# Four GNN layers on one core: two edge stages take pieces of 256 edges instead of 512, and two node stages normalise one turn late

## The chip, the cores and the metric

The kernel runs on one core of a Trainium2 chip. The metric is the device time of one launch in microseconds (us). The engines are named as in the profile: PE (TensorE), PEld (its weight load), DVE (VectorE), ACT (ScalarE), POOL (GpSimd) and SP (SyncE, which here only issues DMAs). A "q" behind a name (SPq) is the engine's sequencer.

## What is computed

A graph of 3125 nodes with 160 features each (64 scalars, 32 vectors of 3) and 100000 edges, sorted by destination. Four message-passing layers follow each other; each is cut here to what the stages around the change do:

```python
x = layernorm(x + L0(x))     # messages of dst nodes, summed by src; then an outer-product update
x = layernorm(x + L1(x))     # edge-weighted messages of src nodes, mean by dst; linear update
x = layernorm(x + L2(x))     # as L0, with other weights
x = layernorm(x + L3(x))     # messages of src nodes, summed by dst; relu(linear) update

# L0 and L2, the part that the change touches
row, col = src, dst
m   = messages(x[col], edge_attr_4)                     # one row an edge
agg = segment_sum(m, row, num_segments=n)               # summed by src
# L1 and L3 end in
x_new = (y - mean(y)) / sqrt(var(y) + 1e-5)             # y = x + L(x), per node
```

## The kernel before, in words

Nodes stand in 25 tiles of 128. Edges are worked on in steps of `GE` = 512 consecutive edges (`JB` = 4 of them on each of 128 partitions) that belong to one tile of nodes; a schedule made on the chip names for each step its first edge (`erow`), its tile (`trow`) and the tile's first node (`tbase`). The loop counts are fixed at their worst case: `NI` = 220 steps of 512.

The stages run one after the other, with a barrier of all engines between them:

- preparation (`prepare_edges`): sorts the edges by source, makes the schedules; `spread_stage` makes the messages of layer 0 and writes them to `made` in HBM, in the order of the sources. It already works on pieces of 256 edges, two a step (`GF`, 208 steps), and loads its records with two DMAs a step (lines 604 to 614).
- **e0** (`collect_stage`, line 772): sums the messages of layer 0 by source. SP reads the step's first edge into a register and starts one DMA of 512 rows of 200 floats from `made` into one of `SL` = 10 slots (lines 811 to 818). DVE makes `rel` (key minus tile base, line 876) and the one-hot matrix `hot` (line 886); PE multiplies it with the rows into one PSUM bank (line 904); DVE adds the bank to `acc` at the step's tile (`add_up`, line 870). ACT loads the weights of all layers meanwhile.
- n0 (`outer_stage`), then **e1** (`edge_loop`, "conv"), then **n1** (`node_stage`, "conv").
- **e2** (`edge_loop`, "plain", line 910): the edge stage of layer 2, summed by source. SP loads six columns of each record (line 979), ACT turns the other end's node number to an integer (`far`, line 1008), POOL gathers 4 times 128 rows of `table` with indirect DMAs (line 997), ACT and DVE make the messages (lines 1034, 1111 to 1117), and DVE then does `relate` (1090), `add_up` (1084) and, in the next step, `hot` (1100). PE sums with `hot` (lines 1217 and 1222).
- n2 (`outer_stage`), **e3** (`edge_loop`, "cross"), **n3** (`node_stage`, "cross").

Nothing schedules the work but the order in which each engine's program is written, and the waits. In e0 and e2 DVE's order of a step is: `hot`, the messages (e2), `relate` of the next step, `add_up` of the step before. In `node_stage`, for each tile, PE transposes and multiplies (`turn`, `multiply`, `prepare`), and DVE makes `y`, its mean and variance, waits for ACT's square root (line 2038), and normalises (lines 2081 to 2091) before it turns to the next tile:

```python
dve.bn_aggr(mv[:, :], stats[:, :]).then_inc(var_ready, 1)
dve.wait_ge(sd_ready, t + 1)
dve.reciprocal(rstd[:, :], sd[:, :]).then_inc(rstd_ready, 1)
```

Of the kernel before, what the change touches and what calls it, by code (L numbers as in the profile page):

```python
# [23 lines left out]
NI = (E + NT * (GE - 1)) // GE  # L24
SL = 10
NJ = NI // SL
assert NI % SL == 0 and EP * EC == E
# [4 lines left out]
STEPS = {GE: 2, GF: -(-NW // P)}  # L32
ER = (NW - E // GF) * GF // P
# [140 lines left out]

def prepare_edges(net, ins, rec_dst, scheds, first, tab):
# [10 lines left out]
    with ExitStack() as kept:  # L186
        pos = {t: net.sb(f"{t}_pos", [EP, EC], F32, kept) for t in keys}
        moved_i = net.sb("moved_i", [1, 1], I32, kept)
        with net.stage() as c:
# [20 lines left out]
            for t, G, sched in scheds:  # L210
# [7 lines left out]
                plans.setdefault(t, []).append((G, H, s, sched))  # L218
            counts_ps = {t: net.ps(f"{t}_counts_ps", [P, 512], c) for t in keys}
# [29 lines left out]
            def _(sp):  # L249
# [10 lines left out]
                def schedule(t):  # L260

                    for G, H, s, sched in plans[t]:
# [8 lines left out]
                        sp.dma_start(sched[0][:, :], row[0]).then_inc(sched_loaded, 16)  # L271
                        sp.dma_start(sched[1][:, :], row[1]).then_inc(sched_loaded, 16)
                        sp.dma_start(sched[2][:, :], row[2].broadcast_to([P, H * P])).then_inc(sched_loaded, 16)
# [24 lines left out]
                sp.wait_ge(sched_loaded, 48 * len(scheds))  # L298
# [85 lines left out]
            def _(dve):  # L384
# [8 lines left out]
                def places(t, n):  # L393
# [28 lines left out]
                    for G, H, plan, _ in plans[t]:  # L422
                        windows(s, G, H, {k: v[:, :] for k, v in plan.items() if k != "dram"})

                def windows(s, G, H, w):
# [21 lines left out]
                    if G == GF:  # L447
# [324 lines left out]
def collect_stage(net, tag, rec, sched, acc, C, layers, fills):  # L772
# [4 lines left out]
    erow, trow, tbase = sched  # L777
    with net.stage() as c:
        recs = net.sb(f"{tag}_recs", [P, SL, JB, BW], F32, c)
# [30 lines left out]
        def _(sp):  # L810
            def load(j, u):
# [46 lines left out]
        def _(dve):  # L858
            dve.memset(acc[:, :, :], 0.0).then_inc(acc_zero, 1)
            dve.wait_ge(acc_zero, 1)  # L860

            def add_up(j, u):

                i = SL * j + u
                t = dve.value_load(trow[0:1, bass.ds(i, 1)], min_val=0, max_val=NT)
                dve.wait_ge(agg_done, i + 1)
                if has(j, u, -1):
                    dve.wait_ge(acc_added, i)
                to = acc[:, bass.ds(t, 1), :].rearrange("p a b -> p (a b)")[:, 0:C]
                dve.tensor_tensor(to, to, agg_ps[u % 2][:, 0:C], ALU.add).then_inc(acc_added, 1)  # L870

            def relate(j, u):

                i = SL * j + u
                dve.wait_ge(rec_loaded[u], 16 * j + 16)
                dve.tensor_scalar(rel[:, u % 2, :], recs[:, u, :, 1], tbase[:, bass.ds(i, 1)], None, ALU.subtract)\
                    .then_inc(rel_ready, 1)

            def body(j, u):
# [3 lines left out]
                if has(j, u, -2):  # L883
# [10 lines left out]
            add_up(NJ - 1, SL - 1)  # L894

        @block.tensor
        def _(pe):
            def body(j, u):
                i, m = SL * j + u, u % 2
                pe.wait_ge(hot_ready, i + 1)  # L900
                if has(j, u, -2):
                    pe.wait_ge(acc_added, i - 1)
                for q in range(JB):
                    last = pe.matmul(agg_ps[m][:, 0:C], hot[:, m, q, :], recs[:, u, q, AW:AW + C], start=(q == 0),  # L904
                                     stop=(q == JB - 1))
# [4 lines left out]
def edge_loop(net, tag, kind, rec, sched, table, acc, C, key=0):  # L910
# [5 lines left out]
    erow, trow, tbase = sched  # L916
    MC = {"plain": C - D, "conv": C, "cross": C}[kind]
    dist, vec = {"plain": (5, 2), "conv": (2, 3), "cross": (2, 3)}[kind]
    with net.stage() as c:
        recs = net.sb(f"{tag}_recs", [P, SL, JB, W], F32, c)  # L920
# [6 lines left out]
        agg_ps = [net.ps(f"{tag}_agg_ps{s}", [P, 512], c) for s in range(2)]  # L927
# [45 lines left out]
        def _(sp):  # L973
            def load(j, u):
                i = SL * j + u
                if has(j, u, -SL):
                    sp.wait_ge(agg_done, i - SL + 1)
                e = sp.value_load(erow[0:1, bass.ds(i, 1)], min_val=0, max_val=E)
                sp.dma_start(recs[:, u, :, :], rec[bass.ds(e, GE), 0:W].rearrange("(p j) w -> p j w", j=JB))\
                    .then_inc(rec_loaded[u], 16)  # L980
# [22 lines left out]
        def _(act):  # L1003
            AHEAD = 2

            def convert(j, u):
                act.wait_ge(rec_loaded[u], 16 * j + 16)
# [62 lines left out]
        def _(dve):  # L1070
# [3 lines left out]
            dve.wait_ge(acc_zero, 1)  # L1074

            def add_up(j, u):

                i = SL * j + u
                t = dve.value_load(trow[0:1, bass.ds(i, 1)], min_val=0, max_val=NT)
                dve.wait_ge(agg_done, i + 1)  # L1080
                if has(j, u, -1):
                    dve.wait_ge(acc_added, i)
                to = acc[:, bass.ds(t, 1), :].rearrange("p a b -> p (a b)")[:, 0:C]
                dve.tensor_tensor(to, to, agg_ps[u % 2][:, 0:C], ALU.add).then_inc(acc_added, 1)  # L1084

# [1185 lines left out]
```

## Time and profile before

| | |
|---|---|
| Median of 3 runs | 6918.79 us (6917.27 to 6943.16) |
| The profiled execution's own time | 6887.79 us |
| Its span | 6886.0 us |
| Busy: PE, DVE, POOL, ACT | 76%, 72%, 52%, 28% |
| Mean granted TensorE clock | 0.89 |

The span is the time from the first to the last instruction of the profiled execution. The shares are means over stages with different limits; a stage has to be read by itself. Durations in the text are of this one execution.

### The profile page before, as it was taken

Reading aid. Unit: us, or ns where it says so; the run is one execution under the profiler, and the core shown is the slowest. Engines: PE = TensorE matmul, PEld = TensorE weight load, DVE = VectorE, ACT = ScalarE, POOL = GpSimd, SP = SyncE. Lnnn points to the kernel's source line nnn. Section 1 sums busy time; section 2 is a strip of 40 time slices with the busy share of each in tenths; the row PEclk is TensorE's granted clock in tenths of the full one; section 3 lists DMA queues with packets and bytes.
Section 4 is the critical chain, followed back from the end, with each engine's and each line's share of the span. In section 5 each row is a group of like instructions: output and inputs, shape, how many; then the busy total and the mean of one; then the engine's idle time right before and its main releaser. Section 6 shows DMA issues by size and latency. Waiting matters only on the chain. (4 is left out here: it accounts for less than half of the span.)

```text
span 6886.0 us, 107196 instructions
## 1 busy us (share of the span) xinstructions
PE 5204.4 (76%) x23276; PEld 3137.1 (46%) x23277; DVE 4925.0 (72%) x11158; ACT 1960.8 (28%) x6698; POOL 3575.3 (52%) x3482
## 2 busy tenths in 40 slices
PE   5177777769899888888877777777799856666666
PEld 4033333359555455555555555555455433333335
DVE  9777777767677789999944555555477787887884
ACT  2132222200111233333322222222111144444443
POOL 0177777710000177777724777777100077777771
PEclk9998888889999899999967888898899978888886
DMA  2344444479333233333342333334433222222234
GB/s 66 93 142 137 135 135 135 135 238 299 121 106 109 77 86 87 88 87 86 86 54 62 77 76 76 76 76 73 83 113 118 90 78 75 77 80 76 79 78 60
DMA packets 680302, 693.36 MB, mean 101 GB/s; under 512 B 343397, under 2 KB 589907, under 8 KB 680047
## 3 DMA queue, kind: packets, MB, share of 16 engines
q0 software_dynamic: 166656, 344.94, 19.0%
q1 hardware_dynamic: 427094, 286.00, 14.2%
q10 hardware_dynamic: 86438, 61.09, 3.7%
q8 instruction: 48, 0.79, 0.0%
q14 instruction: 66, 0.54, 0.0%
HBM read 555.46 MB, written 113.95 MB: 97 GB/s over the span
## 5 line engine op out<-in xcount | busy, mean ns | idle before, releaser
L997 POOL DMA_INDIRECT e_rows<-table,e_far x2640 | 2726.9, 1033 | 2612.9 <-ACT e_far L1008 1812.7
L1228 PE MATMUL e_agg_ps<-e_msg,e_hot 128*128 128x385 f32 (+1 forms) x3520 | 1439.3, 558 | 553.5 <-DVE e_msg L1137 470.2
L1228 PEld LDWEIGHTS e_agg_ps<-e_msg,e_hot 128*128 128x128 f32 x3520 | 719.9, 215 | 1178.1 <-issue 892.9
L765 POOL DMA_INDIRECT made<-sp_made,sp_place x832 | 846.8, 1018 | 562.0 <-DVE sp_made L736 317.9
L625 PE MATMUL sp_row_ps<-tab,sp_hotT 128*128 x1664 | 779.7, 624 | 335.7 <-DVE sp_hotT L708 335.4
L1222 PE MATMUL e_agg_ps<-e_msg,e_hot 128*128 128x288 f32 x1760 | 680.2, 473 | 177.6 <-DVE e_msg L1117 177.2
L625 PEld LDWEIGHTS sp_row_ps<-tab,sp_hotT 128*128 128x128 f32 x1664 | 351.8, 220 | 762.9 <-issue 762.9
L1217 PE MATMUL e_agg_ps<-e_rows,e_hot 128*128 128x160 f32 x1760 | 446.8, 340 | 142.8 <-DMA e_rows<-table,e_far 126.4
L1034 ACT ACTIVATE e_msg<-e_rows,e_recs 128x160 f32<-128x160 f32 x880 | 304.8, 416 | 865.1 <-DMA e_rows<-table,e_far 865.1
L1122 DVE TENSOR_TENSOR e_prod<-e_rows,e_recs 128x384 f32<-128x384 f32 x660 | 402.1, 665 | 204.0 <-DMA e_rows<-table,e_far 203.1
L1217 PEld LDWEIGHTS e_agg_ps<-e_rows,e_hot 128*128 128x128 f32 x1760 | 373.1, 219 | 315.1 <-issue 176.0
L1111 DVE TENSOR_TENSOR e_prod<-e_rows,e_recs 128x384 f32<-128x384 f32 x220 | 123.0, 559 | 545.8 <-DMA e_rows<-table,e_far 545.8
L1038 ACT ACTIVATE e_msg<-e_rows,e_recs 128x64 f32<-128x64 f32 x880 | 296.5, 337 | 725.2 <-DMA e_rows<-table,e_far 721.4
L1036 ACT ACTIVATE e_scaled<-e_rows,e_recs 128x160 f32<-128x160 f32 x880 | 304.6, 416 | 686.0 <-DMA e_rows<-table,e_far 686.0
L1100 DVE TENSOR_TENSOR e_hot<-ramp,e_rel 128x512 f32<-128x512 f32 x660 | 453.1, 686 | 0.6
L1222 PEld LDWEIGHTS e_agg_ps<-e_msg,e_hot 128*128 128x128 f32 x1760 | 330.1, 219 | 224.8 <-ACT e_msg L1034 223.8
L1084 DVE TENSOR_TENSOR acc<-acc,e_agg_ps 128x385 f32 (+2 forms) x660 | 379.5, 575 | 61.2 <-issue 16.4
L1727 DVE TENSOR_TENSOR n_even<-n_xrep,n_arep 128x2048 f32<-128x2048 f32 x104 | 238.1, 2290 | 207.5 <-PE n_us_ps L1412 153.6
L1039 ACT ACTIVATE e_msg<-e_rows,e_recs 128x96 f32<-128x96 f32 x880 | 359.4, 408 | 0.0
L904 PE MATMUL e_agg_ps<-e_recs,e_hot 128*128 128x192 f32 x1760 | 308.1, 334 | 59.7 <-DVE e_hot L886 57.4
L904 PEld LDWEIGHTS e_agg_ps<-e_recs,e_hot 128*128 128x128 f32 x1760 | 282.5, 189 | 85.8 <-DVE e_hot L886 75.1
L665 ACT ACTIVATE sp_by_dist<-sp_row_ps,sp_recs 128x160 f32<-128x160 f32 x832 | 268.2, 390 | 180.9 <-PE sp_row_ps L625 171.2
(343 smaller groups left out, 7932.5 us busy)
## 6 DMA issues: line engine op xcount, KB each, us to landing
e_recs<-made SPq DMA_DIRECT2D x220, 400.0 KB
n_xrep<-n_flat SPq DMA_DIRECT2D x520, 128.0 KB
sp_keyb<-dst_row ACTq DMA_DIRECT2D x416, 128.0 KB
e_rows<-table,e_far POOLq DMA_INDIRECT x2640
n_arep<-n_flat SPq DMA_DIRECT2D x260, 128.0 KB
e_recs<-rec_dst SPq DMA_DIRECT2D x440, 46.0 KB
made<-sp_made,sp_place POOLq DMA_INDIRECT x832
sp_recs<-rec_dst SPq DMA_DIRECT2D x416, 23.0 KB
```

The lines of the kernel that those rows point to most:

```text
L625: last = pe.matmul(row_ps[pair(u, h)][:, n, 0:FW], hotT[:, u % SK, 2 * h + n, :], tab[:, bass.ds(t, 1), :].rearrange("p a f -> p (a f)"), ...
L765: pool.indirect_dma_start(made, bass.IndirectOffsetOnAxis(ap=place[:, u, q:q + 1], axis=0), to[:, u % SO, q, :], None).then_inc(stored[u % ...
L904: last = pe.matmul(agg_ps[m][:, 0:C], hot[:, m, q, :], recs[:, u, q, AW:AW + C], start=(q == 0), stop=(q == JB - 1))
L997: pool.indirect_dma_start(rows[:, u, q, :], None, table[0:NT * P, :], bass.IndirectOffsetOnAxis(ap=far[:, u, q:q + 1], axis=0))\
L1034: last = act.activation(msg[:, u % 2, q, 0:D], rows[:, u, q, 0:D], ACT.Copy, scale=by)
L1039: last = act.activation(msg[:, u % 2, q, VD:4 * VD].rearrange("p (k f) -> p k f", k=3)[:, :, 0:V0], rows[:, u, q, S0:D].rearrange("p (f k) ...
L1084: dve.tensor_tensor(to, to, agg_ps[u % 2][:, 0:C], ALU.add).then_inc(acc_added, 1)
L1100: dve.tensor_tensor(hot[:, m, :, :], net.ramp[:, :].unsqueeze(1).broadcast_to([P, JB, P]), rel[:, m, :].unsqueeze(2).broadcast_to([P, JB, ...
L1122: last = dve.tensor_tensor(prod[:, b, :, :].rearrange("p j (k f) -> p j k f", k=3), vk, e3[:, :, b:b + 1].unsqueeze(3).broadcast_to([P, JB ...
L1217: pe.matmul(agg_ps[m][:, 0:D], hot[:, m, q, :], rows[:, u, q, 0:D], start=(q == 0), stop=False, skip_group_check=True)
L1222: last = pe.matmul(agg_ps[m][:, D:C], hot[:, m, q, :], msg[:, m, q, :], start=False, stop=(q == JB - 1), skip_group_check=True)
L1228: last = pe.matmul(agg_ps[m][:, 0:C], hot[:, m, q, :], msg[:, m, q, 0:C], start=(q == 0), stop=(q == JB - 1))
```

## The change

The source-sorted stages e0 and e2 get a schedule in pieces of `GF` = 256 edges, two pieces a step. Each piece belongs to one tile of its own, so a step may span two tiles. There are `NW` = 416 pieces at worst, 208 steps. Per step SP now issues two loads of half the size, PE's four column groups go to two PSUM banks (two each), and DVE adds twice, with one register load of the tile for each. The number of slots is `SLF` = 8. The fine schedule by source stays in HBM and is loaded at the start of e0 and again at the start of e2, by three DMAs that the stage waits for; the old one lay in SBUF throughout. e1 and e3 keep steps of 512 edges and 10 slots.

In `node_stage` DVE's loop is cut in two: `residual` of a tile, then `norm` of the tile before; ACT takes the square root of a tile ahead of the copies for a later tile (`turned`) instead of behind them.

```diff
+SLF = 8
 def collect_stage(net, tag, rec, sched, acc, C, layers, fills, fine=False):
+    SL, NI, W2 = (SLF, NS, WB) if fine else (SLOTS, STEPS_GE, 1)
+    NJ, JW, GW = NI // SL, JB // W2, GE // W2
...
-        agg_ps = [net.ps(f"{tag}_agg_ps{s}", [P, 512], c) for s in range(2)]
+        agg_ps = [[net.ps(f"{tag}_agg_ps{s}{w}", [P, 512], c) for w in range(W2)] for s in range(2)]
...
+            if reload:
+                load_schedule(sp, sched, [d.rearrange("(o n) -> o n", o=1) for d in net.steps_in_dram[reload]],
+                              sched_here)
+                sp.wait_ge(sched_here, 48)
...
-                e = sp.value_load(erow[0:1, bass.ds(i, 1)], min_val=0, max_val=E)
-                sp.dma_start(recs[:, u, :, :], rec[bass.ds(e, GE), 0:BW].rearrange("(p j) w -> p j w", j=JB))\
-                    .then_inc(rec_loaded[u], 16)
+                for w in range(W2):
+                    e = sp.value_load(erow[0:1, bass.ds(W2 * i + w, 1)], min_val=0, max_val=TOTAL - GW)
+                    sp.dma_start(recs[:, u, w * JW:(w + 1) * JW, :],
+                                 rec[bass.ds(e, GW), 0:BW].rearrange("(p j) w -> p j w", j=JW))\
+                        .then_inc(rec_loaded[u], 16)
...
+                if W2 > 1 and has(j, u, -1):
+                    add_up(j + (u - 1) // SL, (u - 1) % SL)
                 if has(j, u, 1):
                     relate(j + (u + 1) // SL, (u + 1) % SL)
                 if has(j, u, -1):
-                    add_up(j + (u - 1) // SL, (u - 1) % SL)
+                    add_up(j + (u - 1) // SL, (u - 1) % SL, W2 - 1)
```

`edge_loop` is changed in the same way. In `node_stage`:

```diff
@@ scalar
-                ahead(turned, j, u, 2)
                 act.wait_ge(var_ready, t + 1)
-                act.activation(sd[:, :], mv[:, 1:2], ACT.Sqrt, bias=net.eps[:, 0:1]).then_inc(sd_ready, 1)
+                if has(j, u, -2):
+                    act.wait_ge(rstd_ready, t - 1)
+                act.activation(sd[:, u:u + 1], mv[:, u, 1:2], ACT.Sqrt, bias=net.eps[:, 0:1]).then_inc(sd_ready, 1)
+                ahead(turned, j, u, 2)
@@ vector
-                dve.bn_aggr(mv[:, :], stats[:, :]).then_inc(var_ready, 1)
+                dve.bn_aggr(mv[:, u, :], stats[:, :]).then_inc(var_ready, 1)
+
+            def norm(j, u):
+                t = 2 * j + u
+                ys = y[:, u, :]
                 dve.wait_ge(sd_ready, t + 1)
...
+            def body(j, u):
+                residual(j, u)
+                if has(j, u, -1):
+                    norm(*prev(j, u))
```

The program's order at three places. On SP, in the loop of e0, one step of before (L815 reads the first edge, L816 is the DMA):

```order
L815 ISA
L815 TENSOR_LOAD src_erow
L815 ISA x2
L816 ISA
L816 DMA e_recs<-made 128x800
L814 REGISTER_ALU
```

and one step of the change:

```order
L837 ISA
L837 TENSOR_LOAD e_erow
L837 ISA x2
L838 ISA
L838 DMA e_recs<-made 128x400
L837 ISA
L837 TENSOR_LOAD e_erow
L837 ISA x2
L838 ISA
L838 DMA e_recs<-made 128x400
L835 REGISTER_ALU
```

Each step has two register loads and two DMAs in a row where it had one. On DVE, in the loop of e2, from the last of a step's messages to the next step's `hot`, before:

```order
L1117 TENSOR_REDUCE e_msg<-e_prod 128x4x32
L1090 ISA
L1090 TENSOR_SCALAR e_rel<-e_recs,src_tbase 128x4
L1079 REGISTER_ALU
L1079 TENSOR_LOAD src_trow
L1079 ISA x2
L1084 ISA
L1084 TENSOR_TENSOR acc<-acc,e_agg_ps 128x448
L1099 REGISTER_ALU
L1100 TENSOR_TENSOR e_hot<-ramp,e_rel 128x512
```

and in the change:

```order
L1175 TENSOR_REDUCE e_msg<-e_prod 128x4x32
L1130 ISA
L1130 TENSOR_LOAD e_trow
L1130 ISA x2
L1136 ISA
L1136 TENSOR_TENSOR acc<-acc,e_agg_ps 128x448
L1146 ISA
L1146 TENSOR_TENSOR e_rel<-e_recs,e_tbase 128x4
...
L1136 TENSOR_TENSOR acc<-acc,e_agg_ps 128x448
L1157 REGISTER_ALU
L1158 TENSOR_TENSOR e_hot<-ramp,e_rel 128x512
```

One addition now stands ahead of `relate` and one behind it (with a register load of its own), so `hot` comes later by one addition and part of a register load. On ACT, in the loop of n3, one tile before (L2018 and L2019 are the relu, L1986 the copies of `turned`, L2038 the square root):

```order
L2018 ACTIVATE n_a_nat<-n_lin_ps 128x64
L2019 ACTIVATE n_a_nat<-n_lin_ps 128x3x32
L2006 REGISTER_ALU
L1986 ACTIVATE n_aggT<-n_aggT_ps 96x128
L1986 ACTIVATE n_vecT<-n_vecT_ps 96x384
L2038 ACTIVATE n_sd<-n_mv,eps 128x1
```

and in the change:

```order
L2079 ACTIVATE n_a_nat<-n_lin_ps 128x64
L2080 ACTIVATE n_a_nat<-n_lin_ps 128x3x32
L2100 ACTIVATE n_sd<-n_mv,eps 128x1
L2067 REGISTER_ALU
L2047 ACTIVATE n_aggT<-n_aggT_ps 96x128
L2047 ACTIVATE n_vecT<-n_vecT_ps 96x384
```

The square root moved from behind the two copies to ahead of them.

## Rows read from the trace of the kernel before

**Rows 1.** Busy time by stretch: e0, then e2; columns in the first line.
```profile
core 0: us, PE busy (x) PEld busy (x) DVE busy (x) ACT busy (x) POOL busy (x), PEclk, DMA share, GB/s
1425.00:1751.00 326.00, 308.11 (x1760) 282.49 (x1760) 252.95 (x661) 15.63 (x37) 0.00 (x0) 0.97 0.90 289
3682.00:4886.00 1204.00, 884.67 (x3520) 664.85 (x3520) 637.10 (x1321) 326.70 (x1100) 902.53 (x880) 0.88 0.35 74
```

**Rows 2.** Groups of instructions in e0: busy us, mean ns | idle before, releasers.
```profile
L886 DVE TENSOR_TENSOR e_hot<-ramp,e_rel 128x512 f32<-128x512 f32 x220 | 150.7, 685 | 4.4 <-issue 4.4
L870 DVE TENSOR_TENSOR acc<-acc,e_agg_ps 128x192 f32 x220 | 78.0, 354 | 64.5 <-PE e_agg_ps L904 56.0 <-issue 8.3
```

**Rows 3.** SP's own waits: engine line, waited for, us in total, times, longest.
```profile
SPq L815 <- PE e_agg_ps L904: 27.4, 107, 4.7
```

**Rows 4.** Line 816, SP's DMAs of e0: ns min/median/max, first and last start us.
```profile
L816 SPq DMA_DIRECT2D e_recs<-made x220: 332/333/837, 1426.4 to 1736.7; - x110
```

**Rows 5.** Timeline of SP at the start of e0, ten loads that wait for nothing.
```profile
1426.44 10.65 SPq L816 DMA_DIRECT2D e_recs<-made  x10
```

**Rows 6.** Timeline of SP in the spread stage's loop, the two loads of one step.
```profile
569.59 1.50 SPq L612 DMA_DIRECT2D sp_recs<-rec_dst  x2
```

**Rows 7.** DMA issues: KB each, median us to landing.
```profile
table<-n_trow SPq DMA_DIRECT2D x26, 192.0 KB, 2.0
```

**Rows 8.** POOL's gathers in e2: the group, then line 997 there by first and last start.
```profile
L997 POOL DMA_INDIRECT e_rows<-table,e_far x880 | 902.5, 1026 | 448.4 <-issue 261.7 <-ACT e_far L1008 182.7 <-PE e_agg_ps L1222 4.0
...
L997 POOL DMA_INDIRECT e_rows<-table,e_far x880: 942/947/1469, 3686.3 to 4865.2; - x176
```

**Rows 9.** Timeline of POOL in e2, somewhat over one step.
```profile
4404.34 0.95 POOL L997 DMA_INDIRECT e_rows<-table,e_far  x1 [0.30 <-issue]
...
4408.09 1.29 POOL L997 DMA_INDIRECT e_rows<-table,e_far  x1 [0.30 <-issue]
4409.69 0.95 POOL L997 DMA_INDIRECT e_rows<-table,e_far  x1 [0.30 <-issue]
```

**Rows 10.** Timeline of DVE in the same step of e2.
```profile
4405.73 0.56 DVE L1111 TENSOR_TENSOR e_prod<-e_rows,e_recs 128x384 f32<-128x384 f32 x1 [2.51 <-DMA e_rows<-table,e_far]
...
4407.13 0.22 DVE L1090 TENSOR_SCALAR e_rel<-e_recs,src_tbase 128x4 f32<-128x4 f32 x1
4407.35 0.62 DVE L1084 TENSOR_TENSOR acc<-acc,e_agg_ps 128x448 f32 x1
4407.88 0.68 DVE L1100 TENSOR_TENSOR e_hot<-ramp,e_rel 128x512 f32<-128x512 f32 x1
```

**Rows 11.** Timeline of DVE and POOL in one step of e1.
```profile
3000.18 0.54 DVE L1084 TENSOR_TENSOR acc<-acc,e_agg_ps 128x385 f32 x1
3000.23 0.94 POOL L997 DMA_INDIRECT e_rows<-table,e_far  x1 [0.30 <-issue]
...
3000.64 0.67 DVE L1100 TENSOR_TENSOR e_hot<-ramp,e_rel 128x512 f32<-128x512 f32 x1
3001.47 0.94 POOL L997 DMA_INDIRECT e_rows<-table,e_far  x1 [0.30 <-issue]
```

**Rows 12.** POOL's gathers in e1, as a group.
```profile
L997 POOL DMA_INDIRECT e_rows<-table,e_far x880 | 852.2, 968 | 1243.2 <-ACT e_far L1008 975.2 <-issue 265.2 <-PE e_agg_ps L1228 2.7
```

**Rows 13.** Waits in n1: engine, operation, waited for, us in total, times, longest.
```profile
DVE n_rstd L2081 <- ACT n_sd L2038: 78.6, 25, 5.7
...
PE n_next_ps L1934 <- ACT n_nT L1986: 19.0, 25, 0.8
```

**Rows 14.** Timeline of ACT in n1, one tile.
```profile
3603.23 0.29 ACT L2038 ACTIVATE n_sd<-n_mv,eps 128x1 f32<-128x1 f32 x1
3604.06 0.64 ACT L1986 ACTIVATE n_nT<-n_nT_ps 64x128 f32<-64x128 f32 x2 [0.54 <-PE n_nT_ps L1918]
```

**Rows 15.** Timeline of ACT and PE in n3, one tile.
```profile
6834.18 0.27 ACT L1986 ACTIVATE n_aggT<-n_aggT_ps 96x128 f32<-96x128 f32 x1 [0.68 <-PE n_vecT_ps L1918]
...
6834.88 0.47 PE L1956 MATMUL n_lin_ps<-n_w_both,n_aggT 96*128 96x64 f32 x1 [0.74 <-ACT n_vecT L1986]
```

More of the change, by code:

```diff
@@ L22 @@
 GE = JB * P
[L24 to L27, printed above, removed]
+STEPS_GE = (E + NT * (GE - 1)) // GE
+SLOTS = 10
+assert STEPS_GE % SLOTS == 0 and EP * EC == E
 GF = 2 * P
@@ L32 @@
 STEPS = {GE: 2, GF: -(-NW // P)}
+SLF = 8
+assert NS % SLF == 0 and SLF % 2 == 0
 ER = (NW - E // GF) * GF // P
@@ L297, in _ @@
                 schedule("dst")
-                sp.wait_ge(sched_loaded, 48 * len(scheds))
+                sp.wait_ge(sched_loaded, 48 * sum(sched is not None for _, _, sched in scheds))
                 for s in range(2):
@@ L891, in body @@
                 if has(j, u, -1):
-                    add_up(j + (u - 1) // SL, (u - 1) % SL)
+                    add_up(j + (u - 1) // SL, (u - 1) % SL, W2 - 1)
             steps(dve, body)
-            add_up(NJ - 1, SL - 1)
+            for w in range(W2):
+                add_up(NJ - 1, SL - 1, w)
         @block.tensor
@@ L901, in body, with edge_loop @@
                 if has(j, u, -2):
[L902 removed]
+                    pe.wait_ge(acc_added, W2 * (i - 1))
                 for q in range(JB):
[L904 to L905 removed]
+                    last = pe.matmul(agg_ps[m][q // JW][:, 0:C], hot[:, m, q, :], recs[:, u, q, AW:AW + C], start=(q % JW == 0),
+                                     stop=(q % JW == JW - 1))
                 last.then_inc(agg_done, 1)
             steps(pe, body)
[L910 removed]
+def edge_loop(net, tag, kind, rec, sched, table, acc, C, key=0, fine=False):
     nc = net.nc
     W = AW if key else rec.shape[1]
[L916 removed]
+    reload = sched if fine else None
+    SL, NI, W2 = (SLF, NS, WB) if fine else (SLOTS, STEPS_GE, 1)
+    NJ, JW, GW = NI // SL, JB // W2, GE // W2
     MC = {"plain": C - D, "conv": C, "cross": C}[kind]
@@ L926, in edge_loop @@
         prod = net.sb(f"{tag}_prod", [P, 3, JB, VD], F32, c)
-        agg_ps = [net.ps(f"{tag}_agg_ps{s}", [P, 512], c) for s in range(2)]
+        agg_ps = [[net.ps(f"{tag}_agg_ps{s}{w}", [P, 512], c) for w in range(W2)] for s in range(2)]
         if kind == "conv":
@@ L973, in _ @@
         def _(sp):
+            if reload:
+                load_schedule(sp, sched, [d.rearrange("(o n) -> o n", o=1) for d in net.steps_in_dram[reload]],
+                              sched_here)
+                sp.wait_ge(sched_here, 48)
             def load(j, u):
@@ L1157, in body @@
                                       e3.unsqueeze(3).broadcast_to([P, JB, 3, S0]), ALU.mult).then_inc(dve_msgs, 1)
+                if W2 > 1 and has(j, u, -1):
+                    add_up(j + (u - 1) // SL, (u - 1) % SL)
                 if has(j, u, 1):
@@ L1160, in body @@
                 if has(j, u, -1):
-                    add_up(j + (u - 1) // SL, (u - 1) % SL)
+                    add_up(j + (u - 1) // SL, (u - 1) % SL, W2 - 1)
             steps(dve, body)
-            add_up(NJ - 1, SL - 1)
+            for w in range(W2):
+                add_up(NJ - 1, SL - 1, w)
         @block.tensor
@@ L1216, in body @@
                     for q in range(JB):
-                        pe.matmul(agg_ps[m][:, 0:D], hot[:, m, q, :], rows[:, u, q, 0:D], start=(q == 0),
+                        pe.matmul(agg_ps[m][q // JW][:, 0:D], hot[:, m, q, :], rows[:, u, q, 0:D], start=(q % JW == 0),
                                   stop=False, skip_group_check=True)
@@ L1221, in body @@
                             pe.wait_ge(dve_msgs, i + 1)
-                        last = pe.matmul(agg_ps[m][:, D:C], hot[:, m, q, :], msg[:, m, q, :], start=False,
-                                         stop=(q == JB - 1), skip_group_check=True)
+                        last = pe.matmul(agg_ps[m][q // JW][:, D:C], hot[:, m, q, :], msg[:, m, q, :], start=False,
+                                         stop=(q % JW == JW - 1), skip_group_check=True)
                 else:
@@ L1227, in body @@
                     for q in range(JB):
-                        last = pe.matmul(agg_ps[m][:, 0:C], hot[:, m, q, :], msg[:, m, q, 0:C], start=(q == 0),
-                                         stop=(q == JB - 1))
+                        last = pe.matmul(agg_ps[m][q // JW][:, 0:C], hot[:, m, q, :], msg[:, m, q, 0:C], start=(q % JW == 0),
+                                         stop=(q % JW == JW - 1))
                 last.then_inc(agg_done, 1)
@@ L2049, in _, with residual @@
             START = 3 if kind == "conv" else 0
-            def body(j, u):
+            def residual(j, u):
                 t = 2 * j + u
@@ L2061, in body @@
                 ys, lin = y[:, u, :], lin_ps[u]
+                if has(j, u, -2):
+                    dve.wait_ge(x_new, t - 1)
                 if kind == "conv":
@@ L2103, in _ @@
             tiles(dve, body)
+            norm(NJT, 0)
 def gnn_kernel(nc, ins, out):
```

125 lines of the change are left out of this document (81 added, 44 removed).

## The prediction

> **What bounds the kernel now.** I read the busy time by stretch first, because the shares of the whole span mix stages with different limits; then, for the two changed edge stages, the groups of instructions, the waits of the queue that loads them, and the timeline of one step.
>
> In e0 PE is busy for 308.11 of 326.00 us at a granted clock of 0.97 [rows 1], which is 308.11 / 220 = 1.40 us a step, and PE is what the stage waits for. But SP stands close behind. Its 220 loads start between 1426.4 and 1736.7 [rows 4], and in all of that time it waits for PE only 27.4 us [rows 3]. So a load keeps SP itself for (310.3 - 27.4) / 219 = 1.29 us, although the DMA instruction is 0.333 us of it [rows 4]; the rest is the register load and the address. The profile counts none of that as busy, and no view but the waits of the queue and these start times shows it.
>
> In e2 the reader should look at POOL. Between its first and last gather (3686.3 to 4865.2, and 0.95 for the last [rows 8]) lie 1179.8 us, or 5.36 a step, and POOL has hardly a pause there but the 0.30 us behind each gather. DVE and ACT wait for the rows that POOL's gathers bring: DVE's first product of a step had 2.51 us of idle time, ended by the gather [rows 10]. Four gathers at the median (0.947 + 0.30) would be 4.99. The missing 0.35 is the fourth gather, which took 1.29 [rows 9]: DVE's `hot` ran from 4407.88 for 0.68 us [rows 10] and was under way when that gather began at 4408.09. In e1 the other two cases stand next to each other [rows 11]: an addition from PSUM was under way when a gather began at 3000.23, and a `hot` began inside it at 3000.64; both that gather and the next took 0.94.
>
> **The change part by part.** The sum is made against the profiled execution of 6887.79 us; the median of the runs, 6918.79, is 31 above it, and I carry the difference over to that median. About 0.5%, 35 us, is what a measurement can tell from no change.
>
> *e0, SP.* 416 loads take the place of 220. The first of a step still waits and closes the loop: 1.29 us as above. The second has no wait. In the spread stage, which has this pair already, the two DMAs of a step last 1.50 us from the start of one to the end of the other [rows 6], so the second comes 1.50 - 0.33 = 1.17 after the first. The mean is 1.23, a step 2.46 us. That is above PE's 1.40. It is also above DVE's step, which becomes 0.685 + 2 x 0.354 [rows 2] + 0.22 = 1.61 us with two register loads beside it. So SP becomes the bound: 416 x 1.23 = 512 us. Ahead of it stands the new load of the schedule, three issues and a landing (a DMA of SP of 192 KB lands in 2.0 us [rows 7]): about 4 us, an estimate. Behind it stands one step of the others, 2.0 + 0.22 + 0.69 + 1.40 + 0.71 = 5 us. Together 521 us against 1750 - 1426 = 324 now: **+197**. Below: the ten loads that wait for nothing [rows 5] give (10.65 - 0.33) / 9 = 1.15 a load, 478 + 9 = 487, +163. Above: 1.29 for every load gives 537 + 9 = 546, +222. The twelve steps saved and the even filling of the steps are in these numbers; they save PE and DVE work that no longer bounds. Eight slots in place of ten cost nothing where SP is late.
>
> *e2, number of steps.* POOL's gathers go from 880 to 832. At today's 5.36 a step that is 12 x 5.36 = -64.
>
> *e2, where `hot` lies.* DVE's second addition (0.62 [rows 10]) and part of its register load stand ahead of the next `hot`. `hot` starts 2.15 us after the step's rows are there (4407.88 - 4405.73) and would now start some 2.7 to 3.0 after. The fourth gather, not delayed, starts 4408.09 - 4405.73 = 2.36 after the rows, the next step's first one 1.25 later, at 3.61. So `hot` would begin inside the fourth gather and end at 3.4 to 3.7, about when the next begins, as in e1 [rows 11], and POOL would lose its 0.35. The step cannot be shorter than 4.99; e1, whose `hot` lies so, has a mean gather of 0.968 [rows 12], 4 x 1.27 = 5.08. I take 5.08: 208 x 5.08 = 1057 against 1180, -123 with the steps saved. The reload of the schedule stands ahead of the first gather: +4. Together **-119**. Bounds: -60 (`hot` still in the way, 208 x 5.36), and -138 + 4 = -134 (4.99 in each step). The additions themselves read PSUM and did not hold a gather up [rows 11]. DVE has the time: it idles 2.51 us a step [rows 10]. SP's second load of a step costs nothing here, since 2.5 us of SP fit into 5.
>
> The Trainium skill, in "SBUF — State Buffer" under "Who interferes with whom", says that VectorE and GpSimd share one pair of ports as an exclusive lock which the one that starts first keeps for its whole instruction, and that a VectorE instruction with at most one SBUF input does not contend. The second half agrees with the addition in [rows 11]. By the first half `hot` and the gathers would exclude each other wherever they meet, which is the first rival below.
>
> *The node stages.* In n1 DVE waits 78.6 us for ACT's square root [rows 13], and this wait goes. But DVE is not what PE waits for there: PE waits for ACT's copies of the transposed result (19.0 us [rows 13]), and that copy came after 0.54 us of idle time that PE's transposes ended [rows 14], not the square root of 0.29 ahead of it. In n3 the loop is PE, then ACT's two copies, then PE (0.74 us of idle PE), and the copy itself had 0.68 us of idle time, ended by PE [rows 15]; the square root fits into that gap in the new order and was outside the loop in the old one. So I cost the reordering at **0**. If the tail's extra `norm` shows, it is one or two us.
>
> *The preparation.* Its schedule by source becomes the fine one, a few instructions on small tiles, and three loads fall away: +1.
>
> Sum: 197 - 119 + 0 + 1 = +79, so 6918.79 + 79 = **6998 us**.
>
> **The rivals.**
>
> 1. *`hot` meets POOL in its new place as well.* POOL is at work nearly all of the step, so by an exclusive lock a shifted `hot` only changes which gather is late, and e2's step stays at 5.36. For: `hot`'s end at 3.4 to 3.7 lies close to the next gather's start at 3.61. Against: e1's `hot` met a gather and neither was longer. e2 gives -60 and the time is 6918.8 + 197 - 60 + 1 = 7057.
> 2. *PE's clock falls in e0.* PE would idle for 1.06 of 2.46 us. If its clock goes from 0.97 (the 2.4 GHz level) to the lower level for the whole stage, a step of PE takes 2.80 and bounds: 208 x 2.80 + 9 = 591, +267, and the time is 7068. Against: e2's PE is busy 885 of 1204 us and still has 0.88 [rows 1].
> 3. *Not slower: SP hides the second load.* If the register load of the second piece ran while the first DMA is being written, a pair would cost SP 1.29 + 0.33 = 1.62, and DVE with its waits would be about as long. e0 takes 208 x 1.65 + 9 = 352, +28; with e2 the sum is -90 and the time 6829. It decides as soon as a pair costs under 1.9 us (208 x 1.9 + 9 = 404, +80). Against: the pair in the spread stage does not overlap [rows 6].
> 4. *The node stages do gain.* If the wait for the square root is what keeps the loops apart, PE's 19.0 us in n1 [rows 13] and 25 x 0.74 in n3 go: -37, and the time is 6961.
>
> **How the numbers follow.** The forecast has 0.57: the SP pair rests on two independent rows, the shift of `hot` on a phase that I know to about 0.2 us. Rival 1 has 0.22, rival 2 0.06, rival 3 0.04, rival 4 0.07; 0.04 is left for what I don't see. The forecast's own bounds are 6918.8 + 163 - 134 + 1 = 6949 and 6918.8 + 222 - 60 + 1 = 7082; the range of 6938 to 7085 takes in these, rivals 1, 2 and 4, and leaves out rival 3 and the rest. Faster by over 0.5% is rival 3 alone, 0.04. Within 0.5% needs e0 at its lower bound and e2 at its best, or rival 4 with part of that: 0.09. Slower has 0.87.
>
> **What would show it.** In e0: the stage near 520 us, SP's wait for PE near zero, PE and DVE with idle time that the loads end, pairs of loads 2.4 to 2.5 us apart. In e2: gathers at 0.95 in all four places, and POOL from first to last gather near 1057 us. In n1 and n3: the same length to 2 us, with DVE's wait for ACT gone. The forecast is wrong if e0 is under 450 us (the pair costs less than 2.1 us), if the fourth gather is still 1.29 or another has become as long, or if a node stage is shorter by 10 us.

## The result

The change is slower: 7007.89 us median of 4 runs (7002.33 to 7017.04) against 6920.61 us (4 runs), a ratio of 1.0125 with an interval of 1.011 to 1.0139, that is +87 us where +79 was forecast (6998 us). The profiled executions lie 7003.93 - 6887.79 = 116 us apart; the one of before was 33 us below its median. Medians of the kernel before were between 6896 and 6921 us from chip to chip, so the experiments below are compared by ratios with runs of before on their own chip. The profiled execution of `e2_hot_early` ran at a granted clock of 0.717, against about 0.90 elsewhere, and took 7129.1 us: its time is left out of the ratios, what its trace shows stands in parentheses in the table, and from it only POOL and DVE in e2 are read.

Busy time in three stretches of the changed kernel (columns in the first line): e0, e2, and e3, whose code the change leaves alone.

```profile
core 0: us, PE busy (x) PEld busy (x) DVE busy (x) ACT busy (x) POOL busy (x), PEclk, DMA share, GB/s
1421.30:1946.60 525.30, 331.05 (x1664) 270.72 (x1664) 312.06 (x833) 15.54 (x37) 0.00 (x0) 0.97 0.65 171
3889.50:4977.70 1088.20, 754.84 (x3328) 553.57 (x3328) 719.55 (x1457) 308.86 (x1040) 803.43 (x832) 0.96 0.36 78
5602.90:6896.60 1293.70, 804.77 (x1760) 397.61 (x1760) 1021.60 (x2641) 532.43 (x1980) 988.33 (x880) 0.83 0.35 75
```

Against [rows 1], e0 is 200 us longer and e2 115 us shorter. PE's clock in e0 is where it was (0.97), although PE is busy for 331 of 525 us now and was for 308 of 326.

SP's DMAs of e0 by line, where [rows 4] had 220 (ns min/median/max, first and last start):

```profile
L838 SPq DMA_DIRECT2D e_recs<-made x416: 332/333/367, 1426.2 to 1938.2; - x139
```

All of SP's waits in the stage, where [rows 3] had 27.4 us of waiting for PE:

```profile
SPq L85 <- PEq L85: 7.4, 1, 7.4
SPq L837 <- DMA e_tbase<-src_steps: 3.0, 1, 3.0
SPq L88 <- PEq L88: 1.0, 2, 0.5
```

The 416 loads start over 1938.2 - 1426.2 = 512.0 us, 1.234 us each, and not one of them waited for PE. SP is busy to the end with its own instructions. Two groups of DVE in e0:

```profile
L896 DVE TENSOR_TENSOR acc<-acc,e_agg_ps 128x192 f32 x416 | 147.2, 354 | 166.1 <-issue 144.4 <-PE e_agg_ps L939 4.2 <-DVE acc L896 4.0
L906 DVE TENSOR_TENSOR e_rel<-e_recs,e_tbase 128x4 f32<-128x4 f32 x208 | 33.3, 160 | 38.5 <-DMA e_recs<-made 35.4
```

DVE's timeline over one step of it:

```profile
1700.21 0.35 DVE L896 TENSOR_TENSOR acc<-acc,e_agg_ps 128x192 f32 x1 [0.69 <-issue]
1700.48 0.69 DVE L918 TENSOR_TENSOR e_hot<-ramp,e_rel 128x512 f32<-128x512 f32 x1
1701.24 0.35 DVE L896 TENSOR_TENSOR acc<-acc,e_agg_ps 128x192 f32 x1
1701.71 0.16 DVE L906 TENSOR_TENSOR e_rel<-e_recs,e_tbase 128x4 f32<-128x4 f32 x1
1702.57 0.35 DVE L896 TENSOR_TENSOR acc<-acc,e_agg_ps 128x192 f32 x1 [0.69 <-issue]
```

Here stands what the forecast did not have. If SP alone bounded the stage, DVE would wait for a load in every step, 0.85 us each time by the forecast's numbers (2.46 - 1.61). The profile shows a wait in 97 of 208 steps and 35.4 us in all. The step shown, 1700.21 to 1702.57, takes 2.36 us and has none. Of it 0.69 us is "issue" ahead of the second add, while the queue of DVE fetches the tile number ("issue" is time in which the engine waits for nothing that the profile shows). Waits under 0.15 us are not shown: `relate` starts 0.47 us after the first add here, and 0.27 us in `e0_two_queues` below, where no load is late, so up to 0.2 us of this step may be one. DVE's own step is then 2.2 to 2.4 us, close to SP's 2.47.

POOL's gathers in e2 as a group, and then the line by first and last start, against [rows 8]:

```profile
L1046 POOL DMA_INDIRECT e_rows<-table,e_far x832 | 803.4, 966 | 433.6 <-issue 230.0 <-ACT e_far L1057 181.3 <-PE e_agg_ps L1283 22.2
```

```profile
L1046 POOL DMA_INDIRECT e_rows<-table,e_far x832: 940/946/1455, 3899.0 to 4955.2; - x167
```

The timeline of POOL, then of DVE, in one step of e2 (parts of both), against [rows 9, 10]:

```profile
4405.77 0.95 POOL L1046 DMA_INDIRECT e_rows<-table,e_far  x1 [0.30 <-issue]
4407.03 0.94 POOL L1046 DMA_INDIRECT e_rows<-table,e_far  x1 [0.31 <-issue]
```

```profile
4403.41 0.56 DVE L1169 TENSOR_TENSOR e_prod<-e_rows,e_recs 128x384 f32<-128x384 f32 x1 [1.26 <-DMA e_rows<-table,e_far]
...
4405.89 0.62 DVE L1136 TENSOR_TENSOR acc<-acc,e_agg_ps 128x448 f32 x1 [0.30 <-issue]
4406.43 0.68 DVE L1158 TENSOR_TENSOR e_hot<-ramp,e_rel 128x512 f32<-128x512 f32 x1
```

From first to last gather are 4955.2 + 0.95 - 3899.0 = 1057.1 us, 5.08 a step. Here `hot` starts 3.02 us after the rows are there, 0.66 us inside a gather, and is over 0.08 us into the next, which is not longer for it.

In n1 the wait for the square root [rows 13] is gone and another stands in its place (waits of n1):

```profile
DVE n_alpha L2131 <- PE n_lin_ps L2019: 84.7, 25, 7.2
ACT n_aggT L2047 <- PE n_vecT_ps L1979: 52.9, 25, 14.6
...
PE n_next_ps L1995 <- ACT n_nT L2047: 19.0, 25, 0.8
```

### The profile page after: what moved, and what is told of

Same layout as the page of the kernel before. It is cut to its first block and busy times, and to the rows that moved or that the text cites. A ratio compares the mean times of both kernels' runs of the same rounds, so it can differ in the third digit from the quotient of the medians.

```text
span 7001.9 us, 111690 instructions
## 1 busy us (share of the span) xinstructions
PE 5098.1 (73%) x22988; PEld 3013.7 (43%) x22989; DVE 5063.2 (72%) x11474; ACT 1941.7 (28%) x6638; POOL 3484.8 (50%) x3434
## 5 line engine op out<-in xcount | busy, mean ns | idle before, releaser
L1046 POOL DMA_INDIRECT e_rows<-table,e_far x2592 | 2642.4, 1019 | 2820.6 <-ACT e_far L1057 2036.3
L1289 PEld LDWEIGHTS e_agg_ps<-e_msg,e_hot 128*128 128x128 f32 x3520 | 721.9, 216 | 1198.2 <-issue 916.4
L1283 PE MATMUL e_agg_ps<-e_msg,e_hot 128*128 128x288 f32 x1664 | 576.1, 429 | 199.4 <-DVE e_msg L1175 197.0
L1136 DVE TENSOR_TENSOR acc<-acc,e_agg_ps 128x448 f32 (+2 forms) x856 | 500.7, 585 | 121.3 <-issue 73.9
L939 PE MATMUL e_agg_ps<-e_recs,e_hot 128*128 128x192 f32 x1664 | 331.0, 342 | 236.2 <-DVE e_hot L918 236.1
L1083 ACT ACTIVATE e_msg<-e_rows,e_recs 128x160 f32<-128x160 f32 x832 | 288.1, 416 | 759.6 <-DMA e_rows<-table,e_far 759.6
L1278 PE MATMUL e_agg_ps<-e_rows,e_hot 128*128 128x160 f32 x1664 | 388.9, 316 | 134.7 <-DMA e_rows<-table,e_far 134.7
L1278 PEld LDWEIGHTS e_agg_ps<-e_rows,e_hot 128*128 128x128 f32 x1664 | 311.7, 197 | 292.0 <-issue 197.4
L1283 PEld LDWEIGHTS e_agg_ps<-e_msg,e_hot 128*128 128x128 f32 x1664 | 276.4, 197 | 243.0 <-ACT e_msg L1083 241.6
```

What stands on the lines that cost most here:

```text
L939: last = pe.matmul(agg_ps[m][q // JW][:, 0:C], hot[:, m, q, :], recs[:, u, q, AW:AW + C], start=(q % JW == 0), stop=(q % JW == JW - 1))
L1046: pool.indirect_dma_start(rows[:, u, q, :], None, table[0:NT * P, :], bass.IndirectOffsetOnAxis(ap=far[:, u, q:q + 1], axis=0))\
L1136: dve.tensor_tensor(to, to, agg_ps[u % 2][w][:, 0:C], ALU.add).then_inc(acc_added, 1)
L1278: pe.matmul(agg_ps[m][q // JW][:, 0:D], hot[:, m, q, :], rows[:, u, q, 0:D], start=(q % JW == 0), stop=False, skip_group_check=True)
L1283: last = pe.matmul(agg_ps[m][q // JW][:, D:C], hot[:, m, q, :], msg[:, m, q, :], start=False, stop=(q % JW == JW - 1), skip_group_check=True)
L1289: last = pe.matmul(agg_ps[m][q // JW][:, 0:C], hot[:, m, q, :], msg[:, m, q, 0:C], start=(q % JW == 0), stop=(q % JW == JW - 1))
```

## The experiments

Stage lengths are those between the barriers in each kernel's trace. They are good to about 1 us. "Long" are gathers of POOL that took over 1.05 us, counted in e2 (of 880, or 832 in pieces of 256) and in e3 (of 880).

| kernel | ratio (interval) | e0 us | e2 us | long in e2 | e3 us | long in e3 |
|---|---|---|---|---|---|---|
| before | 1 | 325 | 1203 | 197 | 1269 | 347 |
| changed | 1.0125 (1.011 to 1.0139) | 525 | 1087 | 53 | 1293 | 437 |
| e0_only | 1.0279 (1.0258 to 1.03) | 524 | 1196 | 181 | 1276 | 353 |
| e2_only | 0.9851 (0.9831 to 0.987) | 328 | 1084 | 44 | 1284 | 383 |
| nodes_only | 0.9989 (0.9976 to 1.0001) | 325 | 1194 | 181 | 1276 | 370 |
| e0_two_queues | 1.007 (1.0048 to 1.0092) | 471 | 1083 | 45 | 1274 | 360 |
| e0_two_queues_one_tile | 0.9893 (0.9866 to 0.9921) | 359 | 1086 | 39 | 1283 | 409 |
| e0_two_adds | 1.024 (1.0219 to 1.0261) | 483 | 1199 | 192 | 1282 | 382 |
| e0_split_two_addresses | 1.0398 (1.0373 to 1.0423) | 599 | 1198 | 183 | 1279 | 378 |
| e0_halves_two_addresses | 1.0298 (1.0267 to 1.0329) | 532 | 1204 | 188 | 1282 | 397 |
| e0_halves_one_address | 1.0113 (1.0084 to 1.0142) | 402 | 1196 | 180 | 1273 | 378 |
| e2_hot_early | 0.9938 (0.9917 to 0.9958) | (394) | (1143) | (179) | (1276) | (347) |
| e2_hot_late | 0.9918 (0.9896 to 0.9939) | 326 | 1135 | 6 | 1274 | 346 |
| e2_and_nodes | 0.9841 (0.9817 to 0.9866) | 327 | 1084 | 41 | 1260 | 314 |

### One part of the change at a time

`e0_only` and `e2_only` make both schedules by source and give each stage its own; the node stages are those of before:

```diff
-    by_dst = schedule("dst", GE)
+    by_src, by_dst = schedule("src", GE), schedule("dst", GE)
...
-    collect_stage(net, "e0", made, ("src", GF), ..., fine=True)
+    collect_stage(net, "e0", made, by_src, ...)
```

(this is `e2_only`; `e0_only` does it to e2 instead).

> Only the summing stage e0 works in pieces of 256 edges, two a step; the second edge stage e2 keeps its pieces of 512 and the node stages their old normalisation. Both theories below put the whole loss here: about 7120 us, 200 over the kernel before, with e0 at 525 us (325 before) and e2 at 1203. If part of e0's loss were given back by something else of the change (the schedule that is left out of the preparation, a later stage that starts better), it would be 7020 to 7100.

> Only the second edge stage e2 works in pieces of 256 edges; e0 and the node stages are those of before. My theory: e2 takes 1088 us as in the changed kernel (1203 before), the rest stays, so 6920 - 115 = about 6805 us. Rival: part of e2's gain hangs on what e0 does (the schedule that e0 no longer holds in SBUF, the state in which it leaves the engines), then 6830 to 6890.

> The kernel before with the new node stages alone (square root and reciprocal one turn late). My theory: the turns are set by ScalarE, so nothing moves: 6920 within 4 us, n1 at 152 to 154 us and n3 at 105. Rival: the earlier squares free VectorE and PE and both stages together give back 20 us or more: 6900 or less.

The parts add up: +2.79% of 6920 is +193 us, -1.49% is -103 and the node stages' -0.11% is -8, together +82 where the change has +87. e2's gain does not hang on e0: the stage takes 1084 us without the other parts and 1087 with them, although `e2_only` as a whole gains 103 us and not the 115 that were expected. The node stages' interval just reaches 1; n1 and n3 have the lengths that were expected, and the rival's 20 us are excluded.

### What bounds e0

Three questions: is it SP, is it DVE, and what part of a load costs SP its time. In `e0_two_queues` the second load of a step goes to POOL's queue, with a semaphore of its own:

```diff
+        @block.gpsimd
+        def _(pool):
+            pool.wait_ge(sched_here, 48)
...
+                    e = pool.value_load(erow[0:1, bass.ds(W2 * i + w, 1)], ...)
+                    pool.dma_start(recs[:, u, w * JW:(w + 1) * JW, :], ...).then_inc(rec_loaded_2[u], 16)
```

> The changed kernel, but the second load of each step in e0 is issued by GpSimd, which is idle there, instead of SyncE. Theory A (the prediction's: SyncE's two loads a step are the bound, and behind it PE's 1.56 us of matmuls a step and VectorE's busy 1.5 us): a step falls to 1.6 to 1.75 us, e0 to 345 to 375 us, the kernel to 6830 to 6860. Theory B (VectorE's own issue is just as long: in the trace of the changed kernel it takes 2.36 us from one step's first add to the next without a wait for a transfer, two register loads of 0.64 us each among it): a step stays at 2.2 to 2.4 us, e0 at 465 to 505 us, the kernel at 6950 to 6990.

e0 took 471 us, as theory B had it. SP now has time, and DVE never waits for a load (SP's wait for PE, then the group of DVE's adds):

```profile
SPq L838 <- PE e_agg_ps L956: 190.8, 200, 3.2
```

```profile
L912 DVE TENSOR_TENSOR acc<-acc,e_agg_ps 128x192 f32 x416 | 147.4, 354 | 161.2 <-issue 132.7 <-DVE acc L912 11.8 <-PE e_agg_ps L956 3.0
```

So relieving SP gives back only 525 - 471 = 54 of the 200 us. `e0_two_adds` goes the other way: the kernel before with two adds and two register loads a step on DVE. Both adds stand behind `relate` there; in the change one stands ahead of it.

```diff
-                t = dve.value_load(trow[0:1, bass.ds(i, 1)], min_val=0, max_val=NT)
+                for w in range(2):
+                    t = dve.value_load(trow[0:1, bass.ds(i, 1)], min_val=0, max_val=NT)
...
+                    dve.tensor_tensor(to, to, agg_ps[u % 2][:, w * C // 2:(w + 1) * C // 2], ALU.add)
```

> The kernel before, with one load of 512 edges a step in e0, but the step's add made as two adds of half the columns, each with a register load of its own, as the changed kernel has two. SyncE's work stays as before. Theory (VectorE's own issue of two register loads is nearly as long as SyncE's two loads): a step takes 2.1 to 2.3 us, e0 465 to 510 us, the kernel 140 to 185 us slower than before. Rival (the second register load hides behind hot's 0.68 us, SyncE alone made e0 longer): e0 at 325 to 390 us, the kernel 0 to 65 us slower.

With one load a step on SP, e0 is 483 us: DVE alone makes it 158 us longer. SP now waits for PE, 187.1 us in all, and the group of DVE's adds is:

```profile
L872 DVE TENSOR_TENSOR acc<-acc,e_agg_ps 128x96 f32 x440 | 111.9, 254 | 186.4 <-DVE acc L872 131.1 <-issue 52.3 <-PE e_agg_ps L906 2.8
```

The profile puts the 131.1 us down to the first add of the step. In the step at 1700.69 us that add was over at 1700.95, while the queue's second fetch ran to 1701.30; the second add began at 1701.54. So it is the fetch that the second add waits for. `e0_two_queues_one_tile` then takes DVE's second register load away from the kernel with two queues and leaves both adds; it leaves out the second piece's tile number and adds that piece to the first one's tile:

```diff
-                t = dve.value_load(trow[0:1, bass.ds(W2 * i + w, 1)], min_val=0, max_val=NT)
+                if w == 0:
+                    tile_of[0] = dve.value_load(trow[0:1, bass.ds(W2 * i, 1)], min_val=0, max_val=NT)
+                t = tile_of[0]
```

> The changed kernel with GpSimd issuing the second load of e0, and VectorE fetching one tile number a step in e0, which both adds use (the second piece is so added to the first piece's tile: the output is not the reference's). Theory (VectorE's two register loads of 0.64 us set the step of 2.26 us once SyncE is relieved): a step takes 2.26 - 0.64 = 1.62 us, e0 345 to 380 us, the kernel 55 to 90 us faster than before. Rival (it is the chain of adds and semaphores on VectorE, not the register loads): e0 440 to 470 us, the kernel 10 to 40 us slower than before.

It took 359 us. The adds are as many and as long; their "issue" has fallen from 132.7 to 8.4 us, and PE is what they wait for now. The 416 half loads are all there too, so the transfers themselves do not bound the stage at 471 or 525 us:

```profile
L916 DVE TENSOR_TENSOR acc<-acc,e_agg_ps 128x192 f32 x416 | 147.2, 354 | 56.8 <-PE e_agg_ps L960 48.0 <-issue 8.4
```

One register load of DVE in each step was worth (471 - 359) / 208 = 0.54 us, or somewhat more, since PE holds the stage up now. The other side is SP by itself: the kernel before with two loads a step, first cut by partitions, then by the four edges of a partition.

```diff
-                e = sp.value_load(...)
-                sp.dma_start(recs[:, u, :, :], rec[bass.ds(e, GE), 0:BW].rearrange(...))
+                for w in range(2):
+                    e = sp.value_load(...)
+                    sp.dma_start(recs[64 * w:64 * w + 64, u, :, :], rec[...].rearrange(...)[64 * w:64 * w + 64])
```

```diff
+                    sp.dma_start(recs[:, u, 2 * w:2 * w + 2, :], rec[...].rearrange(...)[:, 2 * w:2 * w + 2, :])
```

> The kernel before, but each load of e0 made as two loads of half the partitions, each with a register load of its own (of the same address). VectorE and PE do what they did before. Theory (two loads with two register loads cost SyncE 2.4 us a step by themselves): e0 at 220 x 2.45 = 540 us (520 to 555), the kernel 195 to 230 us slower than before. Rival (in the changed kernel SyncE's loads were slow because they followed VectorE's step; by themselves they are quicker): e0 at 330 to 480 us.

> The kernel before, but each load of e0 made as two loads of two of the four edges of every partition (128 partitions and 3200 bytes each, the form of the changed kernel), each with a register load of its own. The earlier split by partitions gave 599 us for e0, over its 555, and its trace showed SyncE's transfer instruction at 0.50 us where that of the changed kernel takes 0.33. Theory (the form of the transfer made that difference, and SyncE's two loads by themselves set 2.4 us a step): e0 at 220 x 2.45 = 540 us (525 to 560), the kernel 200 to 235 us slower. Rival (two loads cost SyncE 2.7 us whatever their form): e0 at 590 to 605 us. Second rival (SyncE followed VectorE): under 480 us.

> The same two loads a step, but both from the one address that a single register load fetches. Theory (the register load with its checks is the larger part of a load's 1.2 us, the transfer instruction 0.33 us with 0.1 us around it): a step of SyncE takes 1.29 + 0.43 = 1.72 us, e0 365 to 395 us, the kernel 40 to 70 us slower than before. Rival (the transfer instruction itself holds SyncE, whoever makes the address): 525 to 560 us.

The first missed: 599 us, 44 over its range. (A load of the changed kernel is 128 partitions of 1600 bytes, not 3200 as the second expectation says; the cut by partitions has 64 of 3200.) The cut by partitions makes SP's transfer instruction itself longer, 0.477 us (0.50 in that expectation) against 0.333. The line of SP's DMAs in the three kernels, in the order above:

```profile
L817 SPq DMA_DIRECT2D e_recs<-made x440: 477/477/627, 1424.0 to 2015.0; - x147
```

```profile
L817 SPq DMA_DIRECT2D e_recs<-made x440: 332/333/467, 1430.8 to 1955.8; - x147
```

```profile
L817 SPq DMA_DIRECT2D e_recs<-made x440: 332/333/1226, 1421.9 to 1815.8; - x147
```

SP waits for PE 0.5 us or less in each of them, so these are SP's own steps. With the form of the changed kernel, two register loads and two DMAs take (1955.8 - 1430.8) / 439 x 2 = 2.39 us a step, and e0 is 532 us, in its range: SP alone, with nothing else changed, costs 207 us. With one register load the step is (1815.8 - 1421.9) / 439 x 2 = 1.79 us. This is over what was expected (1.72), and e0's 402 us is 7 over its range; the kernel's +1.13%, 78 us, is 8 over. A register load with its address so costs SP 0.60 us, and a DMA behind it 1.79 - 1.29 = 0.50, the 0.33 of the instruction and 0.17 around it.

So the 200 us have two causes that do not add: either alone would cost 158 (DVE) or 207 us (SP), and the longer hides the other.

### What e2 gains from

`e2_hot_early` is `e2_only` with the next step's `hot` between `relate` and the second add:

```diff
                     relate(j + (u + 1) // SL, (u + 1) % SL)
+                    if W2 > 1:
+                        make_hot(j + (u + 1) // SL, (u + 1) % SL)
                 if has(j, u, -1):
                     add_up(j + (u - 1) // SL, (u - 1) % SL, W2 - 1)
```

> The kernel with only e2 in pieces of 256 edges, but with the next step's hot put between relate and the second add instead of behind it, so that it starts about 0.1 us ahead of a gather's start instead of 0.6 us ahead of the next one's. Theory (a hot that is under way when a gather starts holds that gather): one gather of each step takes 1.29 us or more again in place of 0.95, 208 x 0.34 = 72 us at least, e2 at 1150 to 1175 us, the kernel 30 to 55 us faster than before. Rival (the gain comes from the 12 steps fewer and the smaller pieces; where hot lies does not matter): e2 stays at 1084 to 1090 us, the kernel 100 to 115 us faster than before.

`e2_hot_late` is the kernel before with one instruction more:

```diff
+                if tag == "e2":
+                    dve.tensor_copy(spare[:, :], agg_ps[u % 2][:, 0:C])
                 dve.tensor_tensor(to, to, agg_ps[u % 2][:, 0:C], ALU.add).then_inc(acc_added, 1)
```

> The kernel before, with pieces of 512 edges, and one more VectorE instruction in each step of e2: a copy of the step's PSUM tile to SBUF that nobody reads, ahead of the add, so that hot starts 0.5 us later. Theory (where hot lies against the gathers decides): all four gathers take 0.95 us, 220 x 0.34 = 76 us less, e2 at 1120 to 1135 us, the kernel faster by 65 to 85 us though it does more. Rival (the pieces decide, the place of hot does not): e2 at 1195 to 1210 us, or longer by up to 220 x 0.6 = 130 us if VectorE's extra work lies on the path.

The first is -0.62%, -43 us, as the theory had it; its one traced e2, 1143 us, is 7 below the range. A gather that starts with `hot` under way is long again (timeline of POOL, then of DVE, in one step):

```profile
4406.18 0.95 POOL L1046 DMA_INDIRECT e_rows<-table,e_far  x1 [0.30 <-issue]
4407.43 1.33 POOL L1046 DMA_INDIRECT e_rows<-table,e_far  x1 [0.30 <-issue]
```

```profile
4407.26 0.69 DVE L1156 TENSOR_TENSOR e_hot<-ramp,e_rel 128x512 f32<-128x512 f32 x1
```

The second does more work on DVE and is 0.82% faster, 57 us (8 under what was expected). `hot` begins 0.19 us inside a gather, and the mean of all 880 gathers is that of the undisturbed ones. Its timeline of POOL and of DVE, and then the groups of both lines:

```profile
4405.96 0.95 POOL L999 DMA_INDIRECT e_rows<-table,e_far  x1 [0.30 <-issue]
```

```profile
4406.15 0.68 DVE L1104 TENSOR_TENSOR e_hot<-ramp,e_rel 128x512 f32<-128x512 f32 x1
```

```profile
L999 POOL DMA_INDIRECT e_rows<-table,e_far x880 | 833.7, 947 | 451.6 <-issue 235.5 <-ACT e_far L1010 186.0 <-PE e_agg_ps L1226 30.2
...
L1104 DVE TENSOR_TENSOR e_hot<-ramp,e_rel 128x512 f32<-128x512 f32 x220 | 150.7, 685 | 0.1
```

The gathers' own time is the gain: from the kernel before [rows 8] POOL is busy for 902.5 - 833.7 = 69 us less and the stage is 67 us shorter, while POOL's idle time is what it was (448.4, now 451.6 us). PE's granted clock in e2 rose as well, from 0.88 to 0.98 (0.96 in the changed kernel), but the gathers waited for PE only 4.0 us before, and 30.2 us here.

How much longer a gather becomes goes by what is left of `hot` when it starts. In the kernel before, 117 gathers began with 0.4 to 0.5 us left, 0.455 in the mean, and took 0.329 us more than the undisturbed 0.946; 19 began with 0.6 to 0.7 left, 0.625 in the mean, and took 0.499 more. In the changed kernel 77 began with less than 0.1 us left, and none took longer. The 13 that began within 0.05 us of `hot`'s own start took no longer either; there `hot` did, 0.73 to 0.77 us in place of 0.685.

The two halves of e2's gain so stand apart. `e2_hot_early` has the pieces and the 12 steps fewer, and 43 us of the gain. `e2_hot_late` has the place of `hot` alone, and 57. Together they are 100 us, where `e2_only` has 103.

### The part that gains

`e2_and_nodes` is the changed kernel with e0 as before (the edit is the one shown for `e2_only`).

> The part of the change that gains: e2 in pieces of 256 edges and the new node stages, with e0 as before. If the parts add up: that of e2 alone with nothing more, 98 to 108 us faster than before, e0 at 325 us and e2 at 1084 to 1088 us. If the node stages give something that their own run was too coarse to show: up to 120 us faster.

It has the lowest ratio of all: 6792.76 us against 6901.6, -1.59% or 110 us, just over the 98 to 108 that were expected if the parts add up, and its interval overlaps that of `e2_only` for the most part. So the node stages' own gain, if there is one, is not told apart here. With `hot` still later, as in `e2_hot_late`, a gather's mean would fall from 0.961 to 0.947 us; from these two means that is an estimate of 832 x 0.014 = 12 us more, which was not tried.

## Why the prediction was right, and where not

- **e0, +197 forecast, +200 measured.** The term and its working held: 1.234 us a load against 1.23, 512.0 us for all against 512, no wait of SP for PE. The step that failed is "DVE's step, which becomes 1.61 us with two register loads beside it". Only the first is beside it: its register load runs at 1700.43 us in the step shown, while `hot` does (from 1700.48), and the add follows `hot` after 0.08 us. The second stands behind `relate` in DVE's program. `relate` starts at 1701.71, the register load at 1701.83 and the add only at 1702.57, with the 0.69 us of "issue" ahead of it. DVE's step is about 2.2 us (in `e0_two_queues` (471 - 9) / 208, with the 9 us around the loop of the forecast), not 1.61. It did not show in the sum because 2.2 is still below SP's 2.46. It did show in what was said to be seen, PE and DVE with idle time that the loads end: DVE had 35.4 us of it, and PE's idle time, 236.1 us, was ended by DVE's `hot`. And a reader who had mended e0 from that paragraph, by moving a load to another queue, would have gained 54 us and not the 525 - (208 x 1.61 + 9) = 181 that it gives.
- **e2, -119 forecast, -115 measured.** First to last gather took 1057.1 us against 1057, and `hot` starts 3.02 us after the rows, at the end of the 2.7 to 3.0 that were given. Both halves of the term, steps and place, were shown one by one. Its lower bound was mis-added: 208 x 4.99 = 1038 is 142 under 1180, so with the reload it is -138 and not -134, which would have moved the forecast's own lower bound from 6949 to 6945. "Gathers at 0.95 in all four places" held for most: 53 of 832 are long, where 197 of 880 were.
- **Rival 1** (`hot` meets POOL in its new place as well) did not come, but `e2_hot_early` shows that it was a matter of 0.8 us (there `hot` starts 2.22 us after the rows, 4407.26 - 4405.04): in another order of the same instructions it is what happens, and costs 0.9938 - 0.9851 of the kernel's time, 60 us.
- **Rival 2** fell: the granted clock of e0 is 0.97 as before. **Rival 3** fell: a pair of loads costs SP 2.39 to 2.47 us, with or without DVE's part. **Rival 4** fell: `nodes_only` is within 0.25% of before.
- **The node stages, 0.** n1 is 1.6 us longer (154.3 against 152.7) and n3 0.5 shorter. DVE's wait moved from the square root (78.6 us) to PE's result (84.7 us), and PE's wait for ACT's copies is 19.0 us, as it was.
- **The preparation, +1.** e0 begins 4 us earlier than before (1420.9 us against 1425.2), within what the kernels above show (1420.6 to 1429.6).
- **What was not in the sum:** e3 is 24 us longer than in the trace of before, and n0 6 us. `e2_and_nodes` has e3 at 1260 us and `e2_only` at 1284 with the same e3, so this is a spread between executions. The count of long gathers goes with it: 314 in the shortest, 437 in the longest.

In "SBUF — State Buffer", under "Who interferes with whom", the Trainium skill says that a VectorE instruction with two inputs in SBUF contends with a GpSimd instruction that reads SBUF, and that who issues first decides. The first agrees. By start times, 191 of the 880 gathers of e2 in the kernel before began with `hot` alone under way, and their mean was 1.283 us; in `e2_hot_late` 205 began with the add from PSUM under way, mean 0.946, none long. The second agrees in one direction only: where the gather is first, as for 217 of the 220 `hot` in `e2_hot_late`, `hot` keeps its 685 ns and the gather its 946.

## What to carry to other kernels

Count the instructions of an engine's queue as work: a load at an address from a register cost SP 1.2 to 1.3 us here, DVE's fetch of a tile number 0.54 us where nothing ran beside it, and neither is in the busy shares. When an edit doubles such fetches on two engines, cost both chains in full, in program order with their waits, before naming one the bound: mending one gave 54 of 200 us. Where POOL's gathers bound a stage, look at what DVE has under way at the moment a gather begins, and move the instruction with two SBUF inputs (here `hot`) to just behind that moment, even at the price of an idle copy.

## What the runs showed that was not expected

- A useless copy of 0.62 us on DVE in each of 220 steps made the kernel 0.82% faster (0.61 to 1.04).
- SP's transfer instruction takes 0.333 us for 128 partitions with 1600 bytes each and 0.477 us for 64 partitions with 3200 bytes each, the same number of bytes. With 128 partitions of 3200 bytes it takes 0.333 us too [rows 4].
- e3 varies by 33 us between executions with the same code (1260 to 1293), and the number of gathers held up varies with it (314 to 437). What puts an execution at one end or the other is open.
